# Quartered first weights, an earlier table queue and another order on every engine in an eight-core two-layer block

### What is the reference?

```python
def _L0_xattn_ref(x, h_ctx_kv, wq, wk, wv, wo, wk_ctx, wv_ctx, q_norm_w, k_norm_w):
    q = (x @ wq).reshape(B, L, 16, 128)          # 16 query heads, 4 key/value heads
    k = (x @ wk).reshape(B, L, 4, 128)
    v = (x @ wv).reshape(B, L, 4, 128)
    q, k = rms_norm(q, q_norm_w), rms_norm(k, k_norm_w)
    k_ctx = rms_norm((h_ctx_kv @ wk_ctx).reshape(B, T, 4, 128), k_norm_w)
    v_ctx = (h_ctx_kv @ wv_ctx).reshape(B, T, 4, 128)
    q = q * cos + rotate_half(q) * sin
    k = k * cos + rotate_half(k) * sin
    # attention over [ctx, own], own part causal, then @ wo
...
def _L0_ffn_ref(x, w_gate, w_up, w_down):
    h = silu(x @ w_gate) * (x @ w_up)
    return _sparsify_2to4(h) @ w_down            # the 2 largest of each 4 are kept
...
x = x + tanh(g_xattn[0]) * _L0_xattn_ref(_layernorm(x), ctx_2048, ...)
x = x + tanh(g_ffn[0]) * _L0_ffn_ref(_layernorm(x), ...)
x = x + tanh(g_xattn[1]) * _L1_xattn_ref(_layernorm(x), ctx_2048, ctx_2048)   # 16 heads of 32, causal
x = x + tanh(g_ffn[1]) * _L1_ffn_ref(_layernorm(x), w1, b1, w2, b2)           # quantised, sign weights, gelu
```

### Which lines change?

- kc is loaded and split in quarters, vc, k, q0 and v in halves; TensorE takes each quarter for both token blocks before the next (`project_both`), and waits for the share of a piece that it needs.
- Six small tables (identity, key norm weights, cos, sin, query norm weights, causal mask) are issued on the ScalarE queue before anything else; the gates and `later` follow q1 on the SyncE queue. Before, four went out on ScalarE's queue and five on GpSimd's, all after the context had arrived.
- The products of cos and sin with the norm weights move from VectorE to GpSimd.
- The rms factor is multiplied in with cos and sin, head by head (`turn_scaled`, 8 instructions on 128x128), and the separate 128x512 multiplication after the addition is gone. Rotated queries alternate between two pairs of buffers.
- 30 warm-up matmuls in place of 38, and another order of work on all engines.

```diff
-EARLY = ("kc", "vc", "k")
+EARLY = {"kc": 4, "vc": 2, "k": 2, "q0": 2, "v": 2}
+DVE, POOL = "dve", "pool"
+SHARED = {"kc": ((DVE, 1),) * 4, "vc": ((DVE, 2),) * 2, "k": ((DVE, 2),) * 2, "q0": ((DVE, 2),) * 2,
+          "v": ((DVE, 2), (POOL, 1), (POOL, 1))}

...
+    k_cos_w, k_sin_w = qt[0][:, 0:TT, :], qt[0][:, TT:2 * TT, :]
+    turned_cos, turned_sin = [by_cos[:], x_odd[:, 0, :]], [by_sin[:], x_odd[:, 1, :]]
...
+        def load_parts(name):
+            n, parts = position(name), EARLY[name]
+            to, before = raw_at(n), before_in_raw(n)
+            if before is not None:
+                sp.wait_ge(w_first, before + 1)
+                await_second(sp, ORDER[before])
+            for j in range(parts):
+                cols = slice(j * PIECE // parts, (j + 1) * PIECE // parts)
+                arrived = w_arrived[to] if j == parts - 1 else part_arrived[name, j]
+                sp.dma_start(raw[to][:, cols], io["weights"][n, :, cols]).then_inc(arrived, 16)
...
         sp.dma_start(ctT[:], ctxT_in).then_inc(ctT_arrived, 16)
-        load_halves(0)
+        load_parts("kc")
         sp.dma_start(x_even[:], x_in).then_inc(x_arrived, 16)
-        load_halves(1)
-        load_halves(2)
-        for n in range(3, len(ORDER)):
+        load_parts("vc")
+        load_parts("k")
+        load_parts("q0")
+        load_parts("v")
+        load_piece(5)
+        sp.dma_start(gates[:, 0:2], io["g_xattn"].partition_broadcast(P)).then_inc(gates_arrived, 16)
+        sp.dma_start(gates[:, 2:4], io["g_ffn"].partition_broadcast(P)).then_inc(gates_arrived, 16)
+        sp.dma_start(later[:], io["c_later"]).then_inc(later_arrived, 16)
+        for n in range(6, len(ORDER)):
             load_piece(n)
         sp.wait_ge(down_done, 6)
         sp.dma_start(ctx[:], ctx_in).then_inc(ctx_arrived, 16)
...
-        pool.dma_start(qw[:], io["L0_xattn_q_norm_w"].partition_broadcast(P)).then_inc(qw_arrived, 16)
-        pool.dma_start(by_sin[:, 0:P], io["c_diag_mask"]).then_inc(mask_arrived, 16)
-        pool.dma_start(gates[:, 0:2], io["g_xattn"].partition_broadcast(P)).then_inc(gates_arrived, 16)
-        pool.dma_start(gates[:, 2:4], io["g_ffn"].partition_broadcast(P)).then_inc(gates_arrived, 16)
-        pool.dma_start(later[:], io["c_later"]).then_inc(later_arrived, 16)
...
-        def queries(u):
-            pool.wait_ge(q_mul, u + 1)
-            pool.tensor_tensor(by_cos[:], by_cos[:], by_sin[:], ALU.add).then_inc(q_summed, 1)
+        def add_keys(i):
+            pool.wait_ge(k_mul, i - TT + 1)
+            pool.wait_ge(KT_full, i - 1)
+            pool.tensor_tensor(kn[i % 2][:], turned_cos[i % 2], turned_sin[i % 2], ALU.add).then_inc(kn_done, 1)
+
+        def query_factors(u):
             pool.wait_ge(q_var, u + 1)
             pool.tensor_tensor(rq[u % 2][:], qv[u % 2][:], minus_half[:, 0:GROUP], ALU.pow).then_inc(rq_done, 1)
-            pool.wait_ge(q_summed, u + 1)
-            pool.wait_ge(rq_done, u + 1)
-            pool.tensor_tensor(by_head(by_cos[:], GROUP), by_head(by_cos[:], GROUP), per_head(rq[u % 2][:], GROUP, HD),
-                               ALU.mult).then_inc(q_added, 1)
+
+        def add_queries(u):
+            pool.wait_ge(q_mul, u + 1)
+            pool.tensor_tensor(turned_cos[u % 2], turned_cos[u % 2], turned_sin[u % 2], ALU.add).then_inc(q_added, 1)

...
+        def key_tables():
+            pool.wait_ge(angles_arrived, 2 * 16)
+            pool.wait_ge(kw_arrived, 16)
+            for angle, tab in ((k_cos, k_cos_w), (k_sin, k_sin_w)):
+                pool.tensor_tensor(tab, angle[:], kw[:].rearrange("p (a d) -> p a d", a=1).to_broadcast([P, TT, HD]),
+                                   ALU.mult).then_inc(key_tables_done, 1)
+
+        def query_tables():
+            pool.wait_ge(qw_arrived, 16)
+            for angle, tab in ((k_cos, q_cos), (k_sin, q_sin)):
+                pool.tensor_tensor(tab[:], angle[:], qw[:].rearrange("p (a d) -> p a d", a=1).to_broadcast([P, TT, HD]),
+                                   ALU.mult).then_inc(query_tables_done, 1)
...
-                pe.wait_ge(*second_done(name))
                 after(pe, q_mul, u)
                 after(pe, q_sq, u)
-            last = three_passes(pe, Q[:], [(nt_hi[:, k, tok], nt_lo[:, k, tok], hi_of(name)[:, k, :], lo_of(name)[:, k, :])
-                                           for k in (2 * half, 2 * half + 1)], start=half == 0, stop=half == 1)
+            for k in (2 * half, 2 * half + 1):
+                await_second(pe, name, k)
+                last = three_passes(pe, Q[:], [(nt_hi[:, k, tok], nt_lo[:, k, tok], hi_of(name)[:, k, :], lo_of(name)[:, k, :])],
+                                    start=k == 0, stop=k == DC - 1)
...
+        def project_both(name, banks, full, k):
+
+            s_hi, s_lo = (ct_hi, ct_lo) if name in ("kc", "vc") else (nt_hi, nt_lo)
+            await_second(pe, name, k)
+            for i in range(TT):
+                t = slice(i * P, (i + 1) * P)
+                last = three_passes(pe, banks[i][:], [(s_hi[:, k, t], s_lo[:, k, t], hi_of(name)[:, k, :], lo_of(name)[:, k, :])],
                                     start=k == 0, stop=k == DC - 1)
-            last.then_inc(full, 1)
+                if k == DC - 1:
+                    last.then_inc(full, 1)
...
-        for _ in range(38):
...
+        def warm_up():
+            pe.wait_ge(warm_set, 1)
+            for _ in range(30):
+                pe.matmul(Q[:], junk[:, 0, :], junk[:].rearrange("p h d -> p (h d)"), start=True, stop=True)
+
+        def before_scores():
+            pe.wait_ge(kt_done, 2 * TT)
+            pe.wait_ge(casts, 2)
+
+        warm_up()
+        context_keys(0)
+        context_keys(1)
+        context_keys(2)
+        context_keys(3)
+        tokens(0)
+        tokens(1)
+        context_values(0)
+        context_values(1)
+        context_values(2)
+        context_values(3)
+        turn_keys(0)
+        turn_keys(1)
+        own_keys(0)
+        own_keys(1)
+        own_keys(2)
+        own_keys(3)
         project(0, 0)
         project(0, 1)
-        source_values(2)
-        source_values(3)
...
         for u in range(UNITS):
             prior, ahead = u >= 1, u + 2 < UNITS
             scores(u, 0)
             scores(u, 1)
-            if ahead:
-                project(u + 2, 0)
-            if prior:
-                turn_probs(u - 1, 0)
-                turn_probs(u - 1, 1)
-            if u >= 2:
-                sum_heads(u - 2, 0)
+            if prior: turn_probs(u - 1, 0)
+            if u >= 2: sum_heads(u - 2, 0)
+            if prior: turn_probs(u - 1, 1)
             scores(u, 2)
+            if ahead: project(u + 2, 0)
             scores(u, 3)
-            if u + 1 < UNITS:
-                turn_queries(u + 1)
-            if prior:
-                values(u - 1, 0)
-                turn_probs(u - 1, 2)
-            if u >= 2:
-                sum_heads(u - 2, 1)
-            if prior:
-                values(u - 1, 1)
-                if blocks[u - 1] > 3:
-                    turn_probs(u - 1, 3)
-            if ahead:
-                project(u + 2, 1)
-            if prior:
-                for kb in range(2, blocks[u - 1]):
-                    values(u - 1, kb)
+            if u + 1 < UNITS: turn_queries(u + 1)
+            if prior: turn_probs(u - 1, 2)
+            if ahead: project(u + 2, 1)
+            if prior: values(u - 1, 0)
+            if prior: values(u - 1, 1)
+            if prior and blocks[u - 1] > 3: turn_probs(u - 1, 3)
+            if prior: values(u - 1, 2)
+            if u >= 2: sum_heads(u - 2, 1)
+            if prior and blocks[u - 1] > 3: values(u - 1, 3)
         u = UNITS - 1
...
+        gate_half(2, 0)
+        gate_half(2, 1)
+        gate_half(3, 0)
+        gate_half(3, 1)
+        gate_half(4, 0)
+        gate_half(4, 1)
+        gate_half(5, 0)
+        turn_h(0)
+        gate_half(5, 1)
+        gate_half(6, 0)
+        gate_half(6, 1)
+        turn_h(1)
+        turn_h(2)
+        down(0, 0)
+        gate_half(7, 0)
+        gate_half(7, 1)
+        down(0, 1)
+        down(1, 0)
+        down(1, 1)
...
+        act.dma_start(ident[:], io["c_ident"]).then_inc(ident_arrived, 16)
+        act.dma_start(kw[:], io["L0_xattn_k_norm_w"].partition_broadcast(P)).then_inc(kw_arrived, 16)
+        act.dma_start(k_cos[:], io["c_cos_tok"]).then_inc(angles_arrived, 16)
+        act.dma_start(k_sin[:], io["c_sin_tok"]).then_inc(angles_arrived, 16)
+        act.dma_start(qw[:], io["L0_xattn_q_norm_w"].partition_broadcast(P)).then_inc(qw_arrived, 16)
+        act.dma_start(by_sin[:, 0:P], io["c_diag_mask"]).then_inc(mask_arrived, 16)
+        first_of_context(0)
+        first_part("kc", 0)
+        first_of_context(2)
+        first_part("kc", 1)
+        first_part("kc", 2)
+        first_part("kc", 3)
+        first_part("vc", 0)
+        first_part("vc", 1)
+        keep_tokens(0, T0[0])
+        square_keys(0)
...
+        gate(2)
+        measure(0)
```

(282 more changed lines are left out.)

686 lines of the change are left out of this document (330 added, 356 removed).

### What does the profiler show before the change?

The page is one execution under the profiler, slowest core; times in us unless marked ns, Lnnn a source line. Parts: engine busy times, 40 slices in busy tenths (PEclk is TensorE's granted clock), DMA queues, the critical chain, the costliest instruction groups (busy, mean ns, idle before and its releaser), DMA issues.

```text
span 322.6 us, 4144 instructions; the slowest of 8 cores (318.3 to 322.6 us)
## 1 busy us (share of the span) xinstructions
PE 285.3 (88%) x1402; PEld 206.8 (64%) x1402; DVE 207.3 (64%) x369; ACT 190.6 (59%) x405; POOL 150.1 (47%) x152
## 2 busy tenths in 40 slices
PE   8958995879999999999888996799869999996696
PEld 3636874657877777766666884678757656762252
DVE  0548996375464655644645399899793855648972
ACT  2428834476575764765434760758969558665670
POOL 0312747999988969779015639060330002202300
PEclk9995999799999999999999999599999999999979
DMA  6996730332133030232101987349911400000001
GB/s 117 223 274 240 257 136 1 132 130 83 48 132 131 2 130 16 116 130 84 47 2 36 356 253 269 130 128 314 397 73 65 166 0 1 2 0 0 2 0 65
DMA packets 7443, 37.80 MB, mean 117 GB/s; under 512 B 848, under 2 KB 1872, under 8 KB 3584
## 3 DMA queue, kind: packets, MB, share of 16 engines
q1 hardware_dynamic: 6688, 36.96, 33.1%
q0 software_dynamic: 160, 0.20, 1.4%
q10 hardware_dynamic: 576, 0.39, 0.4%
HBM read 37.03 MB, written 0.52 MB: 116 GB/s over the span
## 4 chain that ended last, share of the span: by engine, by line
PE 45%; DVE 21%; POOL 10%; DMA 10%; ACT 7%; issue 5%; SPq 1%; ACTq 0%; POOLq 0%; DVEq 0%
DMA raw<-in_weights 10%; PE bank L116 7%; PE bank L118 7%; PE bank L117 7%; POOL w_lo L350 6%; PE bank L742 4%; PE bank L764 4%; PE bank L612 2%; PE bank L752 2%; ACT w_hi L917 2%; PE bank L813 2%; PE bank L800 2%; DVE pt_lo L1333 1%; PE bank L602 1%; POOL by_cos L438 1%
## 5 line engine op out<-in xcount | busy, mean ns | idle before, releaser
L350 POOL TENSOR_TENSOR w_lo<-raw,w_hi 128x512 fp32r<-128x512 f32 x64 | 84.0, 1346 | 40.3 <-ACT w_hi L917 40.3
L116 PE MATMUL bank<-w_hi,nt_hi 128*128 128x512 f32 x112 | 46.7, 417 | 10.6 <-DVE h L1395 5.0
L118 PE MATMUL bank<-w_lo,nt_hi 128*128 128x512 f32 x112 | 45.2, 403 | 0.0
L117 PE MATMUL bank<-w_hi,nt_lo 128*128 128x512 f32 x112 | 45.1, 403 | 0.0
L917 ACT ACTIVATE w_hi<-raw 128x2048 fp32r<-128x2048 f32 x21 | 40.4, 1922 | 4.5 <-DMA raw<-in_weights 4.5
L116 PEld LDWEIGHTS bank<-w_hi,nt_hi 128*128 128x128 f32 x112 | 21.8, 195 | 16.3 <-issue 9.4
L992 ACT ACTIVATE prob<-bank,nmax 128x384 f32<-128x384 f32 (+1 forms) x32 | 20.1, 632 | 17.7 <-DVE nmax L1323 17.6
L1333 DVE TENSOR_TENSOR pt_lo<-bank,pt_hi 128x512 fp32r<-128x512 f32 x28 | 18.5, 686 | 18.4 <-ACT pt_hi L999 18.4
L118 PEld LDWEIGHTS bank<-w_lo,nt_hi 128*128 128x128 f32 x112 | 21.9, 195 | 4.9
L117 PEld LDWEIGHTS bank<-w_hi,nt_lo 128*128 128x128 f32 x112 | 21.9, 196 | 4.1
L429 POOL TENSOR_TENSOR rstd<-ve,minus_half 128x1 f32<-128x1 f32 x6 | 3.6, 597 | 39.2 <-DVE ve L1216 39.2
(11 more groups left out here) (207 smaller groups left out, 716.0 us busy)
## 6 DMA issues: line engine op xcount, KB each, us to landing
raw<-in_weights SPq DMA_DIRECT2D x25, 1024.0 KB, 4.9
raw_late<-in_weights SPq DMA_DIRECT2D x4, 1024.0 KB, 8.7
raw<-in_weights SPq DMA_DIRECT2D x6, 512.0 KB, 18.5
b<-in_L_ffn_b SPq DMA_DIRECT2D x1, 1024.0 KB, 4.7
ctT<-in_ctxT SPq DMA_DIRECT2D x1, 512.0 KB, 6.8
x_even<-in_x SPq DMA_DIRECT2D x1, 512.0 KB, 13.2
ctx<-in_ctx SPq DMA_DIRECT2D x1, 512.0 KB, 3.6
out_rows<-x_even SPq DMA_DIRECT2D x2, 256.0 KB, 2.0
```

Of the source, the lines that this page charges most:

```text
L116: pe.matmul(out, wh, xh, start=(start and k == 0), stop=False)
L117: pe.matmul(out, wl, xh, start=False, stop=False)
L118: last = pe.matmul(out, wh, xl, start=False, stop=(stop and k == len(terms) - 1))
L350: eng.tensor_tensor(lo_of(name)[:, k, :], raw4(name)[:, k, :], hi_of(name)[:, k, :].bitcast(F32), ALU.subtract).then_inc(done, 1)
```

### What were the times without the change?

| what | value |
|---|---|
| time, median of 3 | 326.01 us (324.4 to 340.6) |
| the profiled execution | 324.39 us, span of its slowest core 322.6 us |
| PE busy | 285.3 us (88% of the span) |
| DVE busy | 207.3 us (64%) |
| ACT busy | 190.6 us (59%) |
| POOL busy | 150.1 us (47%) |
| DMA | 37.80 MB, mean 117 GB/s |

### What was predicted before the run?

TensorE, busy 88% of the span, was taken as the limit, with savings in its waits and the half-clock stretches after them: 2 + 4 + 3.3 = 9.3 us, from 326.0 to about 317 us, between 310 and 324.

### What happened to the run time?

New time over old: 1.0428, so slower.

The changed kernel takes 338.38 us (median of 4, 337.41 to 344.49) where the kernel before takes 325.2 us: 1.0428 times as long, with a 95% interval of 1.0354 to 1.0502. It is slower, and the forecast was 317 us. In some executions, of the kernel before too, a few cores (two in most of them) have a clearly lower mean clock, and where such cores were profiled they were granted 0.81 for 100 us or more; where a number would mislead for that reason, the cores without it are read.

What follows compares the result with a forecast made beforehand.

Steps and rivals of the forecast that it cites:

- the rest of the new order I price at nothing: The remaining reordering of work on all engines, beyond the moves counted separately: claimed to change the time by nothing.
- The front: Start up to the own keys: tables issued first end the identity wait, kc products start about 2 us sooner; 2 us saved.
- the way to the first scores: Before the first scores, VectorE the bottleneck: about 5 us of tables go to GpSimd, key sum and scaling shrink; 4 us saved.
- The attention units: TensorE stays the limit; eight short VectorE instructions cost more than two long ones, one GpSimd pass less; counted as nothing.
- The feed-forward part: Sizes reduction of 2.27 us moves behind h: 2.3 us less wait, about 1 us less at low clock; 3.3 us saved.
- the 9.3 us of the sum: Whole kernel: total forecast saving, 2 + 4 + 3.3 us, from 326.0 to about 317 us.
- The rival I named: Longer wait before vc, vc and k at half clock, about 10 us; units lose 2 us; near 329 us; no chance given.

### Why was the prediction wrong?

**What decided: idle time at the entry of layer 1, and the half clock behind it.** With the change TensorE is ready for layer 1's attention 6.8 us sooner than before. ScalarE, still busy with passes over the w2 weights, makes the queries (qt) only 3.1 us sooner (243.4 instead of 246.5 us, medians of the cores): TensorE waits 3.0 us for qt and 1.85 us for the first probabilities. Around these waits its clock falls from 2.4 to 1.2 GHz (granted 0.50), for 17 us on two cores, 27 us on five and 44 us on the slowest. The stretch from the first layer-1 scores to the last feed-forward part, 39.1 us before, takes 49.8 us on the median core and 58.1 us on the slowest, which is the one that counts: 19.0 us lost there, less an entry 5.5 us sooner, is the 13.5 us between the spans of the slowest cores. With both waits filled by matmuls without use, the clock stayed at 1.00 and the stretch was 38.8 to 39.0 us on the six cores of the profiled run that weren't granted 0.81. With nothing changed in the kernel before but a 3.4 us wait at that place, made by two more passes of ScalarE, it went from 325.82 to 341.19 us. So the half clock was taken away by filling the waits and brought about by making one. The time itself came back in no run: with both waits filled the kernel took 339.85 us, and some cores of each of its executions had a clock lowered in the other way, to 0.81 where profiled.

**The failed step** is "the rest of the new order I price at nothing": in layer 1's attention it cost 19.0 us on the slowest core. The forecast saved time on TensorE and assumed that the engines behind it would follow; it didn't ask who would be waited for once TensorE came sooner. The profile before had the answer in it: qt's copy ran from 248.49 to 249.09 us, right behind the last pass over w2, and the first layer-1 scores started at 249.7 us, so there was 0.6 us of room (the same on all eight cores). A saving of 6.8 us couldn't pass through there. The forecast also saw low clock as a danger only at the front, before vc, where matmuls of 0.63 us instead of 0.39 were in its rows.

**The front, forecast to save 2 us, and the way to the first scores, 4 us.** Together they measured 0.6 us. The identity's wait did go. But the products of kc didn't start 2 us sooner: they start at 10.4 to 11.8 us on five cores and at 14.2 to 14.5 on three, where before they started at 11.2 to 12.8. On the slowest core the first share of kc reached ScalarE at 12.72 us (10.05 on the slowest core before), and TensorE, with a shorter warm-up, waited 3.58 us for it and then ran at half clock for 6.8 us. What made that share late was not tested. VectorE's products of cos and sin with the norm weights (the tables) were sized right, about 5 us, and taken to be on the path; they weren't alone on it. With these four products alone moved to GpSimd in the kernel before, it took 325.87 us, 0.9993 times its time, with the first scores where they were: GpSimd's own queue (tables, then v, then the norm factor) ended at the same time. In the whole change the own keys are transposed 2.7 us sooner (44.84 instead of 47.54 us on core 4), and then waits of 1.3 us for the sum of the rotated keys and 2.9 us for q_lo (1.8 us on the slowest core before) take most of it; VectorE there waits 1.9 us for ScalarE's squares of the next unit before it splits q. That this wait is what counts was not tested.

**The attention units, forecast at nothing.** Nearly right: 0.9 us gained. Eight 128x128 instructions take VectorE 2.1 us where two 128x512 took 1.3, and it isn't the limit.

**The feed-forward part, forecast to save 3.3 us by moving a 2.27 us reduction behind the product of h.** The saving came, and was larger: from the last attention scores to readiness for layer 1 TensorE needed 97.2 us instead of 102.5, 5.3 us less, though the half of the last down product that now stands ahead of the scores (about 1.5 us) is in the 97.2. The 5.0 us wait for h went whole. In its place stand waits of 2.9 and 3.0 us on the slowest core, with 3.4 us at half clock where the long wait had 6.8. Which of the moves in this part saved how much was not tested. With the 1.5 us gained before it, TensorE is about 8.3 us ahead in all, near the 9.3 us of the sum, but by luck: the steps ahead of the units brought 0.6 us of 6, and this one about 6.8 of 3.3.

**The rival I named** (half clock in the front while vc and k are multiplied, near 329 us) had the right mechanism, a wait and then the half clock, in the wrong place: ahead of the first attention scores no core had more than 7 us of it. The Trainium skill, in TensorE: Matmul & The Clock Gate, section "What's actually happening", says that "the default state is throttled, and activity releases the throttle". The fall agrees with these traces in that, in layer 1's attention, the clock fell to 0.50 only on cores where TensorE had waited there (1.85 to 4.5 us in these runs); not every such wait brought it down. The release doesn't agree: on the slowest core the profile has TensorE busy 20.00 of 20 us at 0.50 from 265 to 285 us. There the measurement decides; what finally gives the clock back in this stretch stays open.

**What stays open.** With the waits filled, the cores without the 0.81 had a median span of 317.1 us against 320.4 us before and 326.1 us with the change, so the change without the clock loss is worth about 3 us, 1%, and not 9 (an estimate from spans of cores, as no whole execution measured it). The first layer-1 scores are 3.8 us sooner than before (243.4 and 247.2 us), which says much the same: ScalarE's lateness took the rest of TensorE's gain. Whether the cores at 0.81 are more frequent because TensorE is busier wasn't settled. Why, with only the second wait filled, the 3.0 us wait left the clock up on two cores, at half for 3.4 us on three and for 20 to 48 us on the others isn't known. Nor was it tried to give ScalarE another order: it waits 1.8, 1.2 and 1.2 us for TensorE between 228 and 235 us, with four or five of its passes over w2 pieces still ahead of qt.

### What carries over to other kernels?

Ahead of any saving on TensorE, look up the next place where it meets another engine and read how long that engine's result had been ready. A saving above that margin turns into idle time, and here waits of 3.0 and 1.85 us at the head of a stretch of small products cost another 6 to 19 us in it, 10.7 on the median core. Where the waiting can't be scheduled away, it can be filled with matmuls: that kept the clock at 1.00 in the stretch, though the kernel's time didn't fall with it here. Fill every wait of the place, since with the first filled the second, of 1.9 us, brought the half clock by itself.

### What did the runs show of the hardware?

- The half clock can last far longer than its cause: with waits of 3.0 and 1.85 us it held for 17 to 44 us, while the profile shows TensorE busy nearly all that time. In the front of the same kernel, with 128x512 products, it held for 6.8 us on the slowest core (13.5 to 20.3 us), after a wait of 3.58 us. That the size of the products makes this difference is not shown.
- How long the clock stays down differs from core to core, and not in step with the length of the wait: with the second wait filled, the same 3.0 us wait left the clock at 0.91 over the next 20 us on one core and at 0.50 on another. With the first filled, the wait of 1.85 us brought 14 to 41 us at half clock on all eight cores.
- VectorE and GpSimd are slower in operations on SBUF when both are at it. The 128x256 table took GpSimd 0.74 us, and 2.98 us where VectorE was splitting weights at the same time (from 29.7 us on). The 128x256 steps of the 2-of-4 choice took VectorE 0.29 us, and about 1.3 us where GpSimd was splitting weights (190 to 201 us, kernel before). The rows show the overlap in time; no run took it away. The Trainium skill, in GPSIMD Engine Reference, section "Specifications", lists the SBUF interfaces as shared with VectorE, with contention for VectorE instructions that have two SBUF inputs; these rows agree.
